# Every third feature unit of a pairwise-interaction tower in the batch layout; dense layers in seven one-bank pieces

### What does this kernel compute?

```python
# ids: (1024, 32); tbl_f: (rows, 64); kernel: (64, 496, 64)
e = stack([tbl_f[ids[:, f]] for f in range(32)], axis=1)   # (1024, 32, 64)
iu, ju = triu_indices(32, k=1)                             # 496 pairs
z = einsum('bpe,fpe,bpf->bp', e[:, iu], kernel, e[:, ju])  # (1024, 496)
h = concatenate([z, dense_ctx], axis=1)                    # (1024, 512)
h = maximum(h @ W_top1 + b_top1, 0)                        # 512 -> 512
h = maximum(h @ W_top2 + b_top2, 0)                        # 512 -> 256
y = h @ W_top3                                             # 256 -> 1
```

### Which lines change?

Of each tile's 24 feature units, eight (every third) become cross units ("C"): two matmuls of 512 columns with the batch on the output's partitions, one VectorE multiply against the gathered rows, and sums along the free axis of eight cells in each of two banks. VectorE sums bank 1 of every cross unit with one `tensor_reduce`, and bank 0 too for every fourth unit and in the first tile; ScalarE sums the rest cell by cell. The remaining 16 feature units are summed in bursts of four, with 256 columns to each of four column groups, so `zt` has two blocks instead of three and `zb` two instead of one. The dense layers of the first three quarters run in seven pieces of one bank each through `prep_ps`, in line with the transposes, and no longer through `t_ps`; `zt` is doubled. The order of units and fills in the first three tiles is changed too.

```diff
-ARING = 6
...
-F_UNITS = [(k, j) for k in range(GROUP, PACKS) for j in range(k // GROUP)]
+ARING = 7
...
+_UNITS = [(k, j) for k in range(GROUP, PACKS) for j in range(k // GROUP)]
+CROSS_UNITS = _UNITS[1::3]
+F_UNITS = [x for n, x in enumerate(_UNITS) if n % 3 != 1]
 B_UNITS = [(g, part) for g in range(GROUPS) for part in range(2)]
-NF, NBU = len(F_UNITS), len(B_UNITS)
-BURST = 6
+NF, NC, NBU = len(F_UNITS), len(CROSS_UNITS), len(B_UNITS)
+NU = NF + NC + NBU
+BURST = 4
 FRING = 2 * BURST
 ROUNDS = NF // BURST
 LAST = TILES * ROUNDS
+ZBLOCKS = 2
...
-    for _m in range(_k // GROUP * GROUP):
-        COL["F", _k, _m] = slice(_at, _at + P)
-        _at += P
+    for _j in range(_k // GROUP):
+        if (_k, _j) in CROSS_UNITS:
+            COL["C", _k, _j] = slice(_at, _at + W)
+            _at += W
+        else:
+            for _m in range(GROUP * _j, GROUP * (_j + 1)):
+                COL["F", _k, _m] = slice(_at, _at + P)
+                _at += P
...
-def z_slot(u, n):
-    at = 2 * u + n
-    return at % 3, at // 3
...
+def z_slot(u, n, half):
+    at = (2 * u + n) * 2 + half
+    return at % 4, at // 4
...
+        return sorted(batch + cross + feature, key=last_pack)
+    mixed = [x for n in range(NC) for x in (cross[n], feature[2 * n], batch[n], feature[2 * n + 1])]
     if t < TILES - 1:
-        every = NF // NBU
...
+        return mixed
+    return [x for n in range(NC) for x in (cross[n], batch[n], feature[n])] + feature[NC:]
...
+def group_free(t, g):
+    return max([COUNT["B", t, 2 * g + 1]] + [COUNT["C", t, u] for u, (_, j) in enumerate(CROSS_UNITS) if j == g])
+def vector_sums(unit):
+    kind, t, u = unit
+    if kind == "B":
+        return ()
+    return (0, 1) if u % VSTEP == 0 or t < EARLY else (1,)
+VSTEP = 4
+EARLY = 1
+SIDE = [x for x in UNITS if x[0] != "F"]
+NTH = {unit: n for n, unit in enumerate(SIDE)}
+VECTOR_COUNT = {x: n + 1 for n, x in enumerate((*unit, n) for unit in SIDE for n in vector_sums(unit))}
...
 TURN_LAG, PIECE_LAG, PIECE_STEP = 16, 24, 8
-PIECES = 4
-PIECE_BANKS = (2, 2, 2, 1)
-PER_QUARTER = sum(PIECE_BANKS)
+SUMS_LAG = 5
+LAYER1, LAYER2 = H1 // P, H2 // P
+PIECES = LAYER1 + LAYER2 + 1
...
-        at.append((min(ROUND_DONE[r] + (3 if r < 2 * ROUNDS else 8), len(UNITS)), 0.5 if r < 2 * ROUNDS else 0.8, ("sums", r)))
+        at.append((min(ROUND_DONE[r] + (3 if r < 2 * ROUNDS else SUMS_LAG), len(UNITS)), 0.5 if r < 2 * ROUNDS else 0.8, ("sums", r)))
...
-PREP_COUNT = {use: n + 1 for n, use in enumerate(x for x in SCHEDULE if x[0] in ("fill", "turn"))}
-TURNS = [x for x in SCHEDULE if x[0] in ("F", "B", "piece")] + [("piece", QUARTERS - 1, piece) for piece in range(PIECES)]
+PREP_COUNT = {use: n + 1 for n, use in enumerate(x for x in SCHEDULE if x[0] in ("fill", "turn", "piece"))}
+TURNS = UNITS + [("piece", QUARTERS - 1, piece) for piece in range(0, PIECES, 2)]
...
-        if x[0] in ("F", "B"):
+        if x[0] in ("F", "C", "B"):
             units += 1
-            if halves and (units % 2 == 0 or x[1] == TILES - 1 and units % 4 == 1):
-                out.append(halves.pop(0))
-            if x[0] == "B":
-                halves += [("half", x[1], x[2], n) for n in range(2)]
+            if banks and (units % 8 in HALF_AT or x[1] < EAGER):
+                out.append(banks.pop(0))
+            if x[0] != "F":
+                banks += [("sum", *x, n) for n in range(2) if n not in vector_sums(x)]
...
+EAGER = 1
+HALF_AT = (0, 1, 2, 4, 5, 6)
...
-            def sum_half(t, u, n):
-                g, part = B_UNITS[u]
-                own = nth(t, u) % ARING
-                act.wait_ge(prod_done, COUNT["B", t, u])
-                begin = g * GROUP_SUMS + (2 * part + n) * NCELLS
-                for f in range(NCELLS):
-                    cells = prod_a[:, own, n, f * EMBED:(f + 1) * EMBED]
-                    last = nc.scalar.activation(cells, cells, ACT.Copy, accum_out=zb[:, t, begin + f:begin + f + 1])
-                if n:
-                    last.then_inc(reduced, 1)
...
+                nc.scalar.activation(zt[:, q % 2, :, half * P:(half + 1) * P], z_ps[:, 0:ZBLOCKS * P], ACT.Copy).then_inc(z_copied, 1)
+            def sum_bank(*who):
+                unit, n = who[:3], who[3]
+                cells, begin = side_cells(unit)
+                act.wait_ge(prod_done, COUNT[unit])
+                for f in range(cells):
+                    product = prod_a[:, NTH[unit] % ARING, n, f * EMBED:(f + 1) * EMBED]
+                    at = begin + n * cells + f
+                    last = nc.scalar.activation(product, product, ACT.Copy, accum_out=zb[:, unit[1], at:at + 1])
+                last.then_inc(scalar_summed, 1)
...
             def copy_layer(q, piece):
...
+                if q < QUARTERS - 1:
+                    source, copied = prep_ps[:, 0:QB], prep_copied
+                    act.wait_ge(prep_done, PREP_COUNT["piece", q, piece])
+                else:
+                    slot, n = last_bank(piece)
+                    source, copied = t_ps[:, slot, n, 0:QB], layer_copied
+                    act.wait_ge(layer_done, piece + 1)
+                if piece < LAYER1:
+                    nc.scalar.activation(h1[:, piece, :], source, ACT.Relu,
+                                         bias=b1_sb[:, piece:piece + 1]).then_inc(copied, 1)
+                elif piece < LAYER1 + LAYER2:
+                    m = piece - LAYER1
+                    nc.scalar.activation(h2[:, m, :], source, ACT.Relu, bias=b2_sb[:, m:m + 1]).then_inc(copied, 1)
+                else:
+                    if q >= 2:
+                        act.wait_ge(y_stored[q % 2], 16 * (q // 2))
+                    nc.scalar.activation(y_sb[:, q % 2, :], source[0:1, :], ACT.Copy).then_inc(copied, 1)
+                    if q < QUARTERS - 1:
+                        act.wait_ge(prep_copied, PREP_COUNT["piece", q, piece])
...
+            def side_slot(unit):
+                n = NTH[unit]
+                if n >= ARING:
+                    there = [SCALAR_COUNT[(*SIDE[n - ARING], bank)] for bank in range(2)
+                             if bank not in vector_sums(SIDE[n - ARING])]
+                    if there:
+                        dve.wait_ge(scalar_summed, max(there))
+                dve.wait_ge(t_done, COUNT[unit])
+                return prod_a[:, n % ARING], t_ps[:, TURN_OF[unit] % TRING]
+            def cross_multiply(t, u):
+                out, product = side_slot(("C", t, u))
+                rows = raw[:, (t * GROUPS + CROSS_UNITS[u][1]) % RING, :]
+                nc.vector.tensor_tensor(out, product, rows.unsqueeze(1).broadcast_to([P, 2, W]),
+                                        ALU.mult).then_inc(prod_done, 1)
+            def vector_sum(unit, n):
+                cells, begin = side_cells(unit)
+                dve.wait_ge(prod_done, COUNT[unit])
+                nc.vector.tensor_reduce(zb[:, unit[1], begin + n * cells:begin + (n + 1) * cells],
+                                        prod_a[:, NTH[unit] % ARING, n, 0:cells * EMBED].rearrange(
+                                            "p (c w) -> p c w", w=EMBED),
+                                        mybir.AxisListType.X, ALU.add).then_inc(vector_summed, 1)
...
+            due = []
+            for unit in UNITS:
+                kind, t, u = unit
                 if kind == "F":
                     feature_multiply(t, u)
+                elif kind == "C":
+                    cross_multiply(t, u)
                 else:
                     batch_multiply(t, u)
+                for who in due:
+                    vector_sum(*who)
+                due = [(unit, n) for n in vector_sums(unit)] if kind != "F" else []
...
+            def cross_transform(t, u):
+                k, j = CROSS_UNITS[u]
+                product = t_ps[:, take_turn(TURN_OF["C", t, u])]
+                pe.wait_ge(prep_copied, pack_copied(t, k))
+                if t == 0:
+                    pe.wait_ge(k_in[k], 16)
+                for n in range(2):
+                    rows = slice(n * EMBED, (n + 1) * EMBED)
+                    last = nc.tensor.matmul(product[:, n, :], xt[rows, slot_of(t, k), :], k_sb[rows, COL["C", k, j]],
+                                            start=True, stop=True)
+                last.then_inc(t_done, 1)
...
             def turn_sums(q):
                 pe.wait_ge(prep_copied, PREP_COUNT["turn", q] - 1)
-                pe.wait_ge(reduced, 2 * (q + 1) * NBU)
+                pe.wait_ge(scalar_summed, tile_sums(2 * q + 1, SCALAR_COUNT))
+                pe.wait_ge(vector_summed, tile_sums(2 * q + 1, VECTOR_COUNT))
...
-                for half in range(2):
-                    last = nc.tensor.transpose(prep_ps[:, half * P:(half + 1) * P], zb[:, 2 * q + half, :], ident_sb[:])
+                for part in range(2):
+                    for half in range(2):
+                        begin = part * QB + half * P
+                        last = nc.tensor.transpose(prep_ps[:, begin:begin + P],
```

(195 more changed lines are left out.)

53 lines of the change are left out of this document (12 added, 41 removed).

### What does the profiler show before the change?

One profiled execution on the slowest core, in us unless ns is written; L12 is line 12 of the kernel. 1 busy time (PEld: TensorE's weight loads), 2 busy tenths in 40 slices (PEclk: granted clock), 3 DMA queues, 4 the chain that ended last, 5 costly groups with the idle time before them and its releaser, 6 DMA issues.

```text
span 434.0 us, 13849 instructions
## 1 busy us (share of the span) xinstructions
PE 409.6 (94%) x5424; PEld 358.3 (83%) x5424; DVE 291.3 (67%) x352; ACT 255.2 (59%) x1880; POOL 242.1 (56%) x260
## 2 busy tenths in 40 slices
PE   0589998999999999989999999999999999999997
PEld 0279896889888788878998888888998988879895
DVE  0157887868697584577888855777888855777720
ACT  1246624954698664476667644766667644989003
POOL 5777777777777777777777777777750000000000
PEclk9999999999999999999999999999999999999999
DMA  8791114211111111111111111111110000000000
GB/s 265 246 332 30 30 26 145 60 27 28 31 28 27 29 29 26 29 29 27 32 29 26 31 29 27 28 29 28 28 28 2 2 2 2 2 2 4 2 2 0
DMA packets 12759, 19.28 MB, mean 44 GB/s; under 512 B 6036, under 2 KB 6296, under 8 KB 12568
## 3 DMA queue, kind: packets, MB, share of 16 engines
q0 software_dynamic: 8192, 8.40, 10.5%
q1 hardware_dynamic: 2592, 8.29, 5.5%
q10 hardware_dynamic: 1912, 1.71, 1.3%
HBM read 18.39 MB, written 0.00 MB: 42 GB/s over the span
## 4 chain that ended last, share of the span: by engine, by line
PE 84%; ACT 5%; DVE 3%; POOL 3%; issue 2%; DMA 2%; ACTq 0%; DVEq 0%
PE t_ps L459 37%; PE z_ps L514 13%; PE t_ps L476 11%; PE t_ps L526 7%; PE z_ps L517 6%; ACT prod_a L340 5%; PE prep_ps L488 4%; PE t_ps L564 3%; POOL raw L294 3%; DVE prod L395 2%; DMA raw<-tbl,ids_sb 1%; DVE prod_a L413 1%; PE t_ps L570 1%; DMA ids_sb<-ids 1%; ACTq L306 0%
## 5 line engine op out<-in xcount | busy, mean ns | idle before, releaser
L294 POOL DMA_INDIRECT raw<-tbl,ids_sb x256 | 241.9, 945 | 80.6 <-issue 76.5
L340 ACT ACTIVATE prod_a<-prod_a 128x64 f32<-128x64 f32 x896 | 214.8, 243 | 76.9 <-DVE prod_a L429 76.6
L395 DVE TENSOR_TENSOR prod<-t_ps,xt 128x1024 f32<-128x1024 f32 x192 | 223.0, 1213 | 27.6 <-PE t_ps L459 24.4
L459 PE MATMUL t_ps<-xt,k_sb 64*128 64x128 f32 x3072 | 197.1, 278 | 2.1 <-ACT xt L316 1.5
L459 PEld LDWEIGHTS t_ps<-xt,k_sb 64*128 64x128 f32 x3072 | 187.0, 190 | 11.7 <-issue 5.4
L340 ACT ACTIVATION_READ_ACCUMULATOR prod_a<-prod_a 128x1 f32 x896 | 168.9, 188 | 0.0
L413 DVE TENSOR_TENSOR prod_a<-t_ps,raw 128x768 f32<-128x768 f32 (+2 forms) x96 | 62.9, 682 | 96.6 <-PE t_ps L476 96.2
L514 PE MATMUL z_ps<-prod,sel_sb 128*32 128x384 f32 x768 | 91.4, 491 | 0.0
L517 PE MATMUL z_ps<-prod,sel_sb 128*32 128x128 f32 x768 | 89.9, 274 | 0.0
L517 PEld LDWEIGHTS z_ps<-prod,sel_sb 128*32 128x32 f32 x768 | 81.3, 110 | 0.0
L476 PE MATMUL t_ps<-k_sb,xt 64*128 64x384 f32 (+4 forms) x448 | 67.8, 413 | 0.7 <-ACT xt L316 0.7
(11 more groups left out here) (15 smaller groups left out, 39.2 us busy)
## 6 DMA issues: line engine op xcount, KB each, us to landing
raw<-tbl,ids_sb POOLq DMA_INDIRECT x256, 2.5
k_sb<-kmat SPq DMA_DIRECT2D x4, 768.0 KB, 4.6
k_sb<-kmat SPq DMA_DIRECT2D x4, 512.0 KB, 6.6
k_sb<-kmat SPq DMA_DIRECT2D x4, 448.0 KB, 5.2
k_sb<-kmat SPq DMA_DIRECT2D x4, 256.0 KB, 6.6
w_sb<-w ACTq DMA_DIRECT2D x1, 1024.0 KB
w_sb<-w ACTq DMA_DIRECT2D x1, 512.0 KB
ids_sb<-ids SPq DMA_DIRECT2D x1, 128.0 KB, 2.3
```

Of the source, the lines that this page charges most:

```text
L294: nc.gpsimd.indirect_dma_start(raw[:, n % RING, begin:begin + EMBED], None, tables[2 * k + f], bass.IndirectOffsetOnAxis(ap=ids_sb[:, t, 2 ...
L340: last = nc.scalar.activation(cells, cells, ACT.Copy, accum_out=zb[:, t, begin + f:begin + f + 1])
L395: nc.vector.tensor_tensor(prod[:, own].rearrange("p n (m b) -> p (n m) b", b=P), t_ps[:, slot].rearrange("p n (m b) -> p (n m) b", b=P), x ...
L459: last = nc.tensor.matmul(t_ps[:, slot, n, i * P:(i + 1) * P], k_sb[rows, cols], xt[rows, x, :], start=True, stop=True)
```

### What were the times without the change?

| | before |
|---|---|
| time, median of 3 (lowest to highest) | 437.45 us (436.4 to 437.82) |
| profiled execution: its own time, span of its trace | 435.83 us, 434.0 us |
| TensorE matmul busy (PE) | 409.6 us, 94% |
| TensorE weight load busy (PEld) | 358.3 us, 83% |
| VectorE busy (DVE) | 291.3 us, 67% |
| ScalarE busy (ACT) | 255.2 us, 59% |
| GpSimd busy (POOL) | 242.1 us, 56% |
| chain that ended last, by engine | PE 84%, ACT 5%, DVE 3%, POOL 3%, issue 2%, DMA 2% |
| granted TensorE clock | full in all 40 slices of the span |

### What happened to the run time?

The edit saved 1.9% of the run time.

The change takes 428.69 us (median, 426.2 to 430.41) against 437.41 us (435.87 to 438.06): a ratio of 0.981, 95% interval 0.979 to 0.983, so 8.7 us or 1.9% faster. Forecast were 415 us and a range from 403; the sign is right, the size is two fifths of what was said.

What follows compares the result with a forecast made beforehand. The prediction took TensorE to bound the kernel where the change acts: 437.5 us, minus 27 us net on TensorE, plus 5 us (3 for stalls, 2 for the first tile), gives 415 us, range 403 to 430.

Steps and rivals of the forecast that it cites:

- TensorE bounds the kernel, what it no longer does comes off if the others follow: From 90 to 390 us TensorE is busy 297.02 of 300 us, so its removed work should come off the time.
- The sums take 29 us off: On TensorE, 64 of 192 feature units lose their summing matmuls, at 0.46 us a unit: about 29 us.
- Net TensorE minus 27: On TensorE, 29 us of sums and 2 us of transforms saved, about 4 us added: net minus 27 us.
- the transposes and dense pieces: On TensorE, shorter bursts, eight more transposes and seven one-bank layer pieces were to add about 4 us.
- the transforms: On TensorE, two wide matmul pairs replace eight narrow ones, about 0.95 us a unit against 0.98: 2 us saved.
- VectorE 343, ScalarE 337 us: VectorE's busy time rises from 291 to 343 us by 86 reductions, ScalarE's from 255 to 337 us by 336 sums.
- All three engines fit, they stall each other for 3 us: Per tile TensorE 47 us, VectorE 43 to 45, ScalarE 44; three product slots and in-order queues cost plus 3 us.
- The first tile keeps back 2 us: The first tile, held by gathers, was to keep back 2 us of the gain.
- The strongest way to slower, VectorE idling as before: If half of VectorE's 13.5 us idle per tile remained, a tile takes 52 us, the kernel 448 us; slower: chance 0.10.
- the 22 us forecast: Whole kernel: 437.5 us less 27 us on TensorE, plus 5 us for stalls and the first tile, gives 415 us.

### Why was the prediction right in sign and wrong in size?

The main cause of the measured outcome: TensorE bounded the kernel, and 64 of 192 feature units no longer need their summing matmuls. The matmuls into `z_ps` were busy for 91.4 us and are busy for 63.5. With its clock full all the way TensorE is busy for 388.0 us against 409.6, so 21.6 us of its work are gone. Of these the kernel as changed shows 8.7 us. In tiles 5 to 8 TensorE is busy for 183.4 of 185.1 us, and was for 197.6 of 198.0: what it gains there is its own shorter work. What the dense pieces' move off the product ring gave by itself was not tried.

What took most of the rest back is ScalarE's queue. ScalarE works through one fixed list; the change gave it 336 more cell sums, and in the first tile a bank sum after every unit instead of every second one, ahead of the copies of transposed packs. In the first tile a sum that waits for VectorE's product holds the copy behind it; in the fourth a plain backlog of sums does, and the transposes done by 184.2 us are copied from 186.83 us on. TensorE waits for the copy: 2.6 and 2.3 us in the first tile, 3.2 us in the fourth (2.0 before). Behind each, the granted clock fell from 2.4 to 1.2 GHz, for 3.4, 3.4 and 6.8 us in the profiled execution; a summing burst of 1.93 us took 3.50. That execution is the slowest on record for the change; in two other runs the same 3.2 us wait was followed by 3.4 us at half clock. Moving only the copies of the first tile up to three sums forward in ScalarE's list gave 423.9 us; moving that of the fourth tile's last group too gave 419.05 us at full clock, 0.960 of before against 0.981 for the change. By the ratios these two places cost 9 us. The Trainium skill, Perfetto Trace Analysis, section Tensor Engine Instruction (MATMUL, LD_WEIGHTS), says that ScalarE, VectorE and GpSimd are strict FIFOs; this trace agrees, with a copy of 0.26 us that begins at 52.92 us though its transposes were done by 49.9.

Point by point:

- "TensorE bounds the kernel, what it no longer does comes off if the others follow": right for tiles 5 to 8, which gained 3.2 us each for 3.4 forecast.
- "The sums take 29 us off": right. A unit's sums cost 0.465 us after as 0.46 before, and with the clock full the busy time on `z_ps` falls by 29.5 us (91.4 to 61.9).
- "Net TensorE minus 27": 21.6 measured. With each record counted up to the start of the next, the sums took 29.5 us less, as forecast, and the transposes and dense pieces 3.9 us more (4 forecast), but the transforms took 4.0 us more (249.2 to 253.2) where 2 less were forecast: this is the term that was wrong. By columns, 0.87 us for 448 gives 0.99 us for 512 and not 0.95, so no saving was to be had against 0.98 for a narrow unit; in tiles 5 to 7 a wide unit took 1.01 us. By tiles the shortfall is mostly in the first three. There VectorE may hold TensorE back in short pieces that the profile counts as busy: with all 86 reductions taken from VectorE, TensorE was busy for 384.8 us instead of 388.0. That this is all of it is not shown.
- "VectorE 343, ScalarE 337 us": 343.3 and 331.6 measured. A reduction of 512 elements takes 674 ns, not the estimated 610.
- "All three engines fit, they stall each other for 3 us": this step failed. It weighed each engine's sum over a tile and never asked in what order ScalarE serves its list; the copies that stand late in that list in two places cost 9 us by themselves. VectorE's load, the kind of stall that the 3 us stood for, cost 4.8 us over tiles 2 to 8, by what they lost when all reductions were taken away. The step also left out that no dense pieces run in the first two tiles, so that TensorE has less to do there: with the copies moved VectorE is busy for 39.87 of 40 us between 30 and 70 us and bounds the first tile, and in the second VectorE (42.2 us) and TensorE (42.3) are both nearly full for its 43.5 us.
- "The first tile keeps back 2 us": it keeps back 9.2 us beyond before, of which 7.0 go with the copies moved (70.5 us in one run, 71.7 in another; 1.6 us can be chance, for with only the fourth tile's transposes moved the first tile ended at 75.9 instead of 77.5). Taking its sixteen reductions away instead gave 3.6 us: one of the two waits fell from 2.6 to 1.1 us, the other stayed.
- The half clock had no term. It was full in all slices before, and the forecast took that as given; in the changed kernel it adds about 5 us of busy time (393.3 against 388.0). The Trainium skill, TensorE: Matmul & The Clock Gate, section What's actually happening, says that the throttled state is the default and that activity releases it; this trace agrees, with a feature unit of 2.08 us at 22.4 us, before the clock rose, and 1.16 at 205.8.
- "The strongest way to slower, VectorE idling as before": did not come. It feared a VectorE idle for half of its former 81 of 300 us; between 90 and 390 us it is idle for 31.3.

Some 5 us remain between the best run, 17.6 us under its runs of before, and the 22 us forecast. By the tiles' times they lie in the first three tiles (70.5, 43.5 and 47.0 us against 68.3, 46.8 and 47.9: 2 us less in sum, where 8 were forecast), and in 2 us more behind the last multiply, where the third quarter's last piece now stands; the fourth tile, rid of a wait that it had before as well, gives 2 us more than forecast. What would mend the first tiles was not tried.

### What carries over to other kernels?

When work moves from the engine that bounds to one with room, write down that engine's list in order and look for short jobs which the bounding engine needs (a copy out of the one PSUM bank, say) behind long ones, whether these wait for a third engine or are only a backlog; its busy share says nothing of this. A wait of two or three microseconds on TensorE is to be priced with the half clock that may follow it, here 3.4 or 6.8 us. Before a wait is acted on, compare its end with all that the instruction waits for: here the profile named VectorE, and the copy on ScalarE had ended 0.09 us before.

### What did the runs show of the hardware?

The granted clock fell to half around waits of TensorE as short as 2.25 us (to 51.37 us, in the run without the first tile's reductions; the second unit behind it took 1.98 us) and 2.24 us (to 51.87 us, in the run with only the fourth tile's transposes moved; the next unit took 2.08 us). In the kernel before a wait of 1.96 us at 186 us left the clock full, and so did one of 2.25 us at 49 us in the run with all reductions gone, and one of 2.21 us that ended at 35.71 us in the run with the transposes moved: the same gap costs the clock in one execution and not in another. The clock row of a page can read full where the clock is not: in the kernel before it is full from the first slice, but a feature unit took 2.08 us at 22.14 us and 1.06 at 32.74. Ten executions of before spread over 2.2 us, nine of the change over 4.2.
